# One store for both heads' sums, one transfer per part of the maxima rows, later ScalarE splits, other order of the first stacks

**Profiler page.** How to read it: one execution, slowest core, us unless ns; L and a number is a source line. 1 busy time by engine, 2 the same in 40 slices (tenths; PEclk the granted TensorE clock), 3 DMA queues, 4 the chain that set the end, 5 groups by cost and what they waited for, 6 DMA issues and landing times. The chain is left out here.

```text
span 529.4 us, 7159 instructions
## 1 busy us (share of the span) xinstructions
PE 441.1 (83%) x2276; PEld 263.0 (50%) x2276; DVE 376.4 (71%) x1054; ACT 255.8 (48%) x359; POOL 193.9 (37%) x265
## 2 busy tenths in 40 slices
PE   1988861875949989888999989998997779889996
PEld 1654540443425545544554545455452657468764
DVE  6899783883628878785878878787795457756542
ACT  1413031023537778756877767766667141333210
POOL 0946753832306544463446534563241100000000
PEclk9959666555769999998999999999998789869999
DMA  9625897726466766677667667673111400000001
GB/s 209 165 77 182 249 291 244 173 62 168 106 167 167 183 189 200 171 178 185 186 184 210 171 182 207 191 200 90 41 31 31 110 1 0 2 0 21 20 1 40
DMA packets 32165, 69.96 MB, mean 132 GB/s; under 512 B 7736, under 2 KB 14840, under 8 KB 28288
## 3 DMA queue, kind: packets, MB, share of 16 engines
q1 hardware_dynamic: 31088, 68.77, 47.3%
q10 hardware_dynamic: 1040, 0.74, 0.6%
HBM read 17.78 MB, written 19.92 MB: 71 GB/s over the span
## 5 line engine op out<-in xcount | busy, mean ns | idle before, releaser
L858 ACT ACTIVATE probs<-st_ps 128x1024 f32<-128x1024 f32 x192 | 151.9, 826 | 72.1 <-PE st_ps L1025 69.9
L1006 PE MATMUL bank<-k_st,q_st 120*128 120x512 f32 (+3 forms) x384 | 140.2, 420 | 23.7 <-DVE causal_sb L903 13.3
L916 DVE CUSTOM_DVE_ANT_0 bank<-bank,causal_sb 128x256 f32<-128x256 f32 (+3 forms) x256 | 122.7, 507 | 33.6 <-PE bank L1006 33.6
L1025 PE MATMUL st_ps<-q_st,k_st 122*128 122x512 f32 (+3 forms) x384 | 111.5, 376 | 23.3 <-DMA q_st<-nmax 19.5
L1006 PEld LDWEIGHTS bank<-k_st,q_st 120*128 120x128 f32 x384 | 75.1, 205 | 109.1 <-DVE mx_part L916 55.4
L920 DVE TENSOR_REDUCE mx_part<-bank 128x1 f32<-128x512 f32 x128 | 87.6, 684 | 33.7 <-PE bank L1006 33.5
L828 POOL TENSOR_SCALAR_AFFINE_SELECT probs<-probs 128x256 f32<-128x256 f32 (+1 forms) x128 | 56.7, 459 | 97.9 <-ACT probs L858 97.8
L1046 PE MATMUL bank<-probs,v_st 128*16 128x512 f32 (+3 forms) x768 | 89.8, 517 | 0.0
L1025 PEld LDWEIGHTS st_ps<-q_st,k_st 122*128 122x128 f32 x384 | 64.8, 197 | 37.7 <-DMA q_st<-nmax 21.5
L165 POOL TENSOR_TENSOR raw<-raw,xnT2r 80x512 fp32r<-80x512 f32 x32 | 40.0, 1279 | 7.5 <-ACT xnT2r L157 7.5
L157 ACT ACTIVATE xnT2r<-num 80x1024 fp32r<-80x1024 f32 x16 | 16.7, 1052 | 40.7 <-DMA num<-parts 36.3
(11 more groups left out here) (185 smaller groups left out, 525.7 us busy)
## 6 DMA issues: line engine op xcount, KB each, us to landing
q_st<-xnT2r SPq DMA_DIRECT2D x32, 320.0 KB
k_st<-xnT2r SPq DMA_DIRECT2D x32, 320.0 KB
parts<-with_cos SPq DMA_DIRECT2D x32, 256.0 KB, 4.0
attended<-av SPq DMA_DIRECT2D x64, 128.0 KB, 4.3
num<-parts SPq DMA_DIRECT2D x8, 640.0 KB, 5.9
raw<-parts SPq DMA_DIRECT2D x8, 640.0 KB, 5.7
q_st<-num SPq DMA_DIRECT2D x8, 320.0 KB
k_st<-num SPq DMA_DIRECT2D x8, 320.0 KB
```

The source lines that it names most:

```text
L858: nc.scalar.activation(probs[:, m % NPT, :, 0:w], st_ps[m % 2][:, :, 0:w], ACT.Exp, scale=SCALE).then_inc(s_ex, 1)
L916: nc.vector.tensor_tensor_reduce(out=ps[:, 0:n], in0=ps[:, 0:n], in1=causal_sb[:, TB - n:TB], scale=1.0, scalar=NEG, op0=ALU.add, op1=ALU. ...
L1006: nc.tensor.matmul(s_ps[e % SRING][:, 0:n], q_st[k % RING][0:SR, h, t * P:(t + 1) * P], k_st[k % RING][0:SR, h, c * TB:c * TB + n], start= ...
L1025: ins = nc.tensor.matmul(st_ps[m % 2][:, h, 0:w], k_st[k % RING][0:SM, h, kb * P:(kb + 1) * P], q_st[k % RING][0:SM, h, q0:q0 + w], start= ...
```

**Timings so far.**

| what | value |
|---|---|
| time, median of 3 runs | 535.04 us (531.24 to 535.27) |
| the profiled execution's own time | 531.16 us |
| its span | 529.4 us |
| busy: PE, DVE, ACT, POOL | 83%, 71%, 48%, 37% |
| 100 to 130 us: PE busy, granted PE clock | 6.91, 9.57 and 7.05 of 10 us each, 0.50 |
| 130 to 150 us: PE busy, granted PE clock | 6.67 and 5.97 of 10 us each, 0.57 and 0.94 |
| 170 to 250 us: PE, DVE, ACT busy, DMA share | 74.03, 61.62, 57.30 of 80 us, 0.68 |
| 250 to 330 us: PE, DVE, ACT busy, DMA share | 76.22, 64.50, 60.22 of 80 us, 0.69 |

**Task.**

```python
q = jnp.concatenate([q_content, q_rope], axis=-1)
k = jnp.concatenate([k_content, k_rope], axis=-1)
scores = jnp.einsum('bhqd,bhkd->bhqk', q, k) * scale
scores = jnp.where(causal[None, None], scores, -jnp.inf)
attn = jax.nn.softmax(scores, axis=-1)
out = jnp.einsum('bhqk,bhkd->bhqd', attn, v)
...
x = x + _L0_attn_ref(xn, ...) + _L0_ffn_ref(xn, ...)
xn = _layernorm(x, axis=-1)
x = x + _L1_attn_ref(xn, L1_attn_W) + _L1_ffn_ref(xn, ...)
```

**Patch.**

- `rows` writes both heads with one transfer per part: two transfers for a pair in place of four.
- The store of a half of the sums is one transfer for both heads in place of two; `attended` has its first two axes swapped for it. The counts of the semaphores follow.
- In the steady part `split_hi` stands at items 9 and 10 in place of 6 and 7.
- In the first block `split_hi` of pair 0, its `split_lo`, `stack_hi` and `stack_lo` come some items later, and `split_hi` of pair 1 moves into the second block.
- At the start of the second block SP issues `stack_lo(1)` before `load_raw(2)`, and the rows of ones for slots 1 to 3 after `stack_hi(2)`. In pair 0 the maxima rows go ahead of `stack_hi(3)`, and `stack_lo(3)` follows the first store; ACT and POOL split pair 3 at later items.

```diff
@@ -40,7 +40,7 @@
 LEAD = 4
 ASLOTS, CSLOTS = 4, 3
 SUM_AT = (1, 3)
-HI_AT = (6, 7)
+HI_AT = (9, 10)
 
 F32, F32R, BF16 = mybir.dt.float32, mybir.dt.float32r, mybir.dt.bfloat16
 ALU = mybir.AluOpType
@@ -88,7 +88,7 @@
 
 def build(nc, a, out):
     parts = nc.dram_tensor("parts", [B * H, 2, QK, T], F32, kind="Internal").ap()
-    att = nc.dram_tensor("attended", [B * H, T // TB, P // 2, TB], F32, kind="Internal").ap()
+    att = nc.dram_tensor("attended", [T // TB, B * H, P // 2, TB], F32, kind="Internal").ap()
 
     with ExitStack() as ctx:
         def sb(name, shape, dt=F32):
@@ -300,9 +300,9 @@
                         load_raw(sp, 1)
                         sp.wait_ge(s_init, 1)
                         ones_rows(sp, 0)
-                    if i == 10:
+                    if i == 13:
                         stack_hi(sp, 0)
-                    if i == 12:
+                    if i == 14:
                         stack_lo(sp, 0)
 
                 for i in range(ASLOTS):
@@ -409,10 +409,8 @@
                                 values[:, 2 * (tb // 2) + half, 4 * (tb % 2):4 * (tb % 2) + 4, :],
                                 bank[tb % 2][:, :].rearrange("p (t f) -> p t f", f=P)[:, :, half * 64:half * 64 + 64], ACT.Copy)
                         ins.then_inc(s_vs, 1)
-                    if i in (9, 10):
-                        split_hi(act, 0, i - 9)
-                    if i in (14, 15):
-                        split_hi(act, 1, i - 14)
+                    if i in (11, 12):
+                        split_hi(act, 0, i - 11)
 
             @block.vector
             def _(dve):
@@ -513,8 +511,8 @@
                         dve.wait_ge(s_sdb, 1)
                         nc.vector.reciprocal(rsb[:, :], sdb[:, :]).then_inc(d_ch, 1)
                         dcount[0] += 1
-                    if i in (10, 11):
-                        split_lo(dve, 0, i - 10, 2)
+                    if i in (13, 14):
+                        split_lo(dve, 0, i - 13, 2)
                 rotate(NR - 1)
 
             @block.tensor
@@ -621,7 +619,7 @@
         def load_attended(sp, b):
             for qb in range(2):
                 for par in range(2):
-                    heads = att[b * H:(b + 1) * H, qb, :, :]
+                    heads = att[qb, b * H:(b + 1) * H, :, :]
 
                     sp.dma_start(den[qb * 64:(qb + 1) * 64, b, par, :],
                                  heads[:, par * 32 + HD, :].rearrange("h (c q) -> h c q", q=P)).then_inc(s_at[b], 16)
@@ -747,37 +745,38 @@
 
             def rows(sp, g2, par, r):
 
-                for h in range(2):
-                    for part in range(2):
-                        sp.dma_start(q_st[r][SR + part:SR + part + 1, h, :].bitcast(F32).rearrange("p (t q) -> p t q", q=P),
-                                     nmax[h * BT:(h + 1) * BT, par, part, :].bitcast(F32)).then_inc(s_row[par], 16)
+                for part in range(2):
+                    sp.dma_start(q_st[r][SR + part:SR + part + 1, :, :].bitcast(F32).rearrange("p h (t q) -> p (h t) q", q=P),
+                                 nmax[:, par, part, :].bitcast(F32)).then_inc(s_row[par], 16)
 
             @block.sync
             def _(sp):
                 stack_hi(sp, 1)
+                stack_lo(sp, 1)
                 load_raw(sp, 2)
-                for r in range(1, RING):
-                    ones_rows(sp, r)
-                stack_lo(sp, 1)
                 sp.wait_ge(s_nl, 1)
                 rows(sp, 0, 0, 0)
                 stack_hi(sp, 2)
+                for r in range(1, RING):
+                    ones_rows(sp, r)
                 load_raw(sp, 3)
                 stack_lo(sp, 2)
 
                 def pair(g):
                     if g == 0:
-                        stack_hi(sp, 3)
                         load_raw(sp, 4)
                     if g + 1 < NG:
                         sp.wait_ge(s_nl, g + 2)
                         rows(sp, 0, (g + 1) % 2, (g + 1) % RING)
-                    if g + 3 < NG:
+                    if g == 0:
+                        stack_hi(sp, 3)
+                    if 0 < g < NG - 3:
                         stack_lo(sp, g + 3)
                     for qb in range(2):
                         sp.wait_ge(s_pvf, 2 * g + qb + 2)
-                        for h in range(2):
-                            sp.dma_start(att[2 * g + h, qb, :, :], av[h * 64:(h + 1) * 64, qb, :]).then_inc(s_av[qb], 16)
+                        sp.dma_start(att[qb, 2 * g:2 * g + 2, :, :].rearrange("h p t -> (h p) t"), av[:, qb, :]).then_inc(s_av[qb], 16)
+                        if g == 0 and qb == 0:
+                            stack_lo(sp, 3)
                         if qb == 0 and g + 5 < NG:
                             load_raw(sp, g + 5)
                         if qb == 0 and g + 4 < NG:
@@ -787,13 +786,13 @@
                     pair(g)
 
                 for qb in range(2):
-                    sp.wait_ge(s_av[qb], 32 * (NG // 2) + 32)
+                    sp.wait_ge(s_av[qb], 16 * (NG // 2) + 16)
                 sp.wait_ge(s_ldl[2], 32 * RING)
                 load_attended(sp, 0)
                 for g in range(3 * RING, NG):
                     pair(g)
                 for qb in range(2):
-                    sp.wait_ge(s_av[qb], 32 * NG + 32)
+                    sp.wait_ge(s_av[qb], 16 * NG + 16)
 
             @block.gpsimd
             def _(pool):
@@ -833,8 +832,10 @@
                         for j in range(NI):
                             if ITEMS[j][1] >= 4 * ITEMS[j][0]:
                                 clear_later(u, r, j)
-                            elif u * RING + r + 3 < NG:
+                            elif 0 < u * RING + r < NG - 3:
                                 split_lo(pool, u * RING + r + 3, j - 4, 4)
+                            if (u, r) == (0, 0) and j >= 8:
+                                split_lo(pool, 3, j - 8, 4)
                             if last and (r, j) == SUM_AT:
                                 sum_numerators(pool, 0)
                         if not last:
@@ -860,11 +861,12 @@
 
                 def evacuate(u, k, qb):
                     act.wait_ge(s_pv, u * (RING * NI) + k * NI + (4 if qb == 0 else NI) + NPT)
-                    act.wait_ge(s_av[qb], 32 * (u * RING + k + 1))
+                    act.wait_ge(s_av[qb], 16 * (u * RING + k + 1))
                     nc.scalar.activation(av[:, qb, :], pv_ps[:, :], ACT.Copy).then_inc(s_pvf, 1)
 
-                for h in range(2):
-                    split_hi(act, 2, h)
+                for g in (1, 2):
+                    for h in range(2):
+                        split_hi(act, g, h)
                 for j in range(LEAD):
                     exps(0, 0, j)
 
@@ -876,8 +878,8 @@
                                 evacuate(u, r, 0)
                             if not (last and k == RING):
                                 exps(u, k, jj)
-                            if (u, r) == (0, 0) and j < 2:
-                                split_hi(act, 3, j)
+                            if (u, r) == (0, 0) and j in (3, 4):
+                                split_hi(act, 3, j - 3)
                             if j in HI_AT and u * RING + r + 4 < NG:
                                 split_hi(act, u * RING + r + 4, j - HI_AT[0])
                             if last and (r, j) == STD_AT:
@@ -895,8 +897,8 @@
 
                 nc.vector.memset(credit[:, 0:1], 0.0).then_inc(s_pv, NPT)
                 for i in range(2):
-                    nc.vector.memset(credit[:, 1 + i:2 + i], 0.0).then_inc(s_av[i], 32)
-                    nc.vector.memset(credit[:, 3 + i:4 + i], 0.0).then_inc(s_row[i], 64)
+                    nc.vector.memset(credit[:, 1 + i:2 + i], 0.0).then_inc(s_av[i], 16)
+                    nc.vector.memset(credit[:, 3 + i:4 + i], 0.0).then_inc(s_row[i], 32)
 
                 nc.vector.memset(mx_part[:, :, :, :], NEG).then_inc(s_set, 1)
                 nc.vector.memset(pv_ps[:, :], 0.0).then_inc(s_pvf, 1)
@@ -931,7 +933,7 @@
                     turned_ps = s_ps[turned_entry(u * RING + k) % SRING][0:2 * BT, 0:P]
                     dve.wait_ge(s_mT, u * RING + k + 1)
 
-                    dve.wait_ge(s_row[par], u * (64 * RING // 2) + 64 * (k // 2) + 64)
+                    dve.wait_ge(s_row[par], 32 * ((u * RING + k) // 2) + 32)
                     nc.vector.tensor_scalar(nmax[:, par, 0, :], turned_ps, -1.0, None, ALU.mult).then_inc(s_nh, 1)
                     dve.wait_ge(s_nh, u * RING + k + 1)
                     nc.vector.scalar_tensor_tensor(out=nmax[:, par, 1, :], in0=turned_ps, scalar=-1.0,
@@ -1018,7 +1020,7 @@
                     w = (qb + 1) * TB - q0
                     m = k * NI + j
                     if j == 0:
-                        pe.wait_ge(s_row[k % 2], u * (64 * RING // 2) + 64 * (k // 2) + 128)
+                        pe.wait_ge(s_row[k % 2], 32 * ((u * RING + k) // 2) + 64)
                     if not (isinstance(u, int) and u * RING * NI + m < 2):
```

**After the run.** Slower: a run takes 3.5% more time than it did.

The changed kernel takes 552.84 us (549.54 to 554.23, four runs) where the kernel before takes 534.27 us: a ratio of 1.0348, 95% interval 1.0284 to 1.0413. It is slower by 18.6 us, outside the predicted range of 519 to 536 us and on the other side.

A forecast was written before the change was run, and what follows sets the result against it. PE sets the pace between 100 and 420 us, with 28.6 us of transfer waits as the ceiling. Gains of 3 us (steady part) and 5 us net (start) sum to 8 us: 527 us, range 519 to 536 us.

The forecast's parts named there:

- The two shifts nearly cancel, so I count only 3 us of the 12.6.: Steady part: rows issued up to 2.7 us earlier, stack some 2.7 us later; 3 us won of 12.6 us row waits.
- The rival named: Later split pushes stacks and rows queued behind, 1 us more in each of 12 pairs: 547 us; slower by over 1%: 0.10.
- gave back 8 us: Start of second block: 8 us off the 13 us gain, for pair 3's late stack and pair 1's later split.
- pair 3's late stack: Start of second block: this stack is now late, part of the 8 us given back.
- The start of the second block: 5 us net gained.: Reordering at the start wins 13 us of waits, of which 8 us are given back: net 5 us.
- The 6.9 us wait for pair 1's rows: Start: pair 1's maxima rows, issued behind a whole stack before, now go ahead of it, so the 6.9 us go.
- the 5.9 us: Start: PE's 5.9 us wait, taken as one for a stack, of which half was expected to go.
- The wait for pair 1's stack: Start: this 3.2 us wait goes, as the stack no longer stands behind a load and the ones rows.

**Why the prediction missed.**

The prediction was 527 us, range 519 to 536 us, faster by over 1% with a chance of 0.64. Measured were 552.84 us against 534.27 us.

**The main cause.** ScalarE splits each pair's q and k at items 9 and 10 in place of 6 and 7. The transfers of the stack wait for it in SyncE's queue, SyncE stands 31.8 us before them between 170 and 390 us (0.7 us before), and the stores, `load_attended` and the maxima rows queue up behind. With the splits put back at items 6 and 7 from pair 1 on and all else as changed, the kernel took 535.81 us in place of 552.84 us: 17.0 us. With the later splits alone added to the kernel before, 551.78 us against 532.07 us: 19.7 us.

**What bounds the stage.** The prediction held that PE sets the pace and that the waits for maxima rows and stacks are what can move the time. That held: putting the splits back cut the row waits from 22.7 to 10.1 us, 12.6 of the 17.0 us.

**The clock was not in the sum.** The prediction priced a wait at its own length. In the traces PE's granted clock falls to 0.50 about the longer waits: after the wait of 6.2 us two matmuls took 1.22 us that took 0.73 us one pair earlier. From 170 to 390 us the kernels measured:

| kernel | PE's waits, us | granted clock |
|---|---|---|
| before | 12.6 for rows | 0.99 |
| changed | 22.7 for rows | 0.96 |
| changed, splits back at 6 and 7 | 10.1 for rows | 0.98 |
| before, with the merged transfers alone | 9.1 for rows | 1.00 |
| before, with the later splits alone | 26.1 for rows | 0.96 |
| changed, stack issued behind the rows | 31.2, none for rows | 0.86 |

By estimate the clock adds 0.02 x 220 = 4.4 us, good to 2 us or so, to the 12.6 us of waits, which fits the 17.0 us. No run changed the clock alone, so its share stays an estimate.

**"The two shifts nearly cancel, so I count only 3 us of the 12.6."** This is the step that failed. The prediction saw both shifts: the stack later by an estimated 2.7 us (measured 2.4 us: it starts 3.6 us ahead of the maxima in place of 6.0 us), and SyncE's queue shorter by the merged transfers. It set one against the other by time of issue. On the chip the merged transfers are worth 9.5 us alone (524.69 us against 534.18 us, with what they gain at the start) and the later splits cost 17.0 us, so the net is 7.5 us lost where 3 us were counted as gained. In the stretch from 170 to 390 us alone, where the 12.6 us of row waits were to shrink by 3, they grew to 22.7 us. The traces show two reasons beside the clock. One is that the shortening shrinks as soon as the queue is blocked: two row transfers took 2.41 us of SyncE behind the late stack, and 1.19 us with free queues. The other is one place that was not looked at: after pair 11 the eight transfers of `load_attended` stand between the late stack and the rows, those rows were issued 8.7 us late, and PE waited 6.2 us for them, against 1.6 us before.

**The rival named.** The prediction's strongest other way was this mechanism, 1 us more in each of 12 pairs, 547 us. Its mechanism was right: the row waits grew by 10.1 us between 170 and 390 us. It held neither the clock nor the first block, and its time of 547 us was still too low. The chance of 0.10 for slower by over 1% was far too low: the trace before already showed nine waits for rows between 170 and 390 us, with PE at 94% between 170 and 330 us, so a delay of the stack had nowhere to hide.

**The first block was not costed at all.** The prediction gave back 8 us for pair 3's late stack and pair 1's later split, but did not read SyncE's queue at the end of the first block. There pair 0's stack now stands between the last projected stores, which left SyncE at 98.7 us in place of 88.6 us, and the second block cannot start before they have landed. With the first block alone put back the kernel took 544.39 us: 8.4 us. That run puts back the splits of this block as well, so the stack's place in the queue is the cause by the timelines and not by a run of its own.

**The start of the second block: 5 us net gained.** This was wrong too. The 6.9 us wait for pair 1's rows did go, as predicted, and the 5.9 us, which the prediction took for a wait for a stack and the profile puts down to nothing it shows, fell to 1.07 us, more than the half that was counted. The wait for pair 1's stack stayed (3.5 us), as pair 1's split now runs only in the second block; with the first block alone put back it was 1.4 us. A 3.8 us wait for the rows of ones is new and was not foreseen, and pair 3's late stack, which was foreseen, costs 5.1 us, by a path that was not: ScalarE's split of pair 4 stands 6.07 us for it, and an exponential that PE needs stands behind that split. Net the new order is worth nothing that can be measured: with both costly parts undone the kernel took 526.54 us, and with the merged transfers alone 524.69 us.

**The sum by runs**: -9.5 (merged transfers) + 17.0 (splits) + 8.4 (first block) + 1.9 (order at the start, as what is left between the last two kernels named, within their noise) = 17.8 us, against 18.6 us measured.

**What to carry to other kernels.**

When a producer is moved later, follow the queue that waits for it: what stands behind that wait, how large the transfers are that go ahead of a small urgent one, and when the small one is due. Costs and gains in one issue queue are not to be set against each other by issue time alone; each needs its own run, as a bundle can hide a gain of 9.5 us under losses of 25 us. An engine's own order is such a queue too: a split that waits for its buffer holds up every exponential behind it. When the profile names a transfer that the waiting instruction does not need, look at what its code waits for. At the end of a stage, what counts is when the last store leaves the queue, so look twice at whatever is issued for the next stage among the last stores.

**What the runs showed of the hardware.**

- The time SyncE spends on issuing the same transfers depends on what is in flight: two row transfers took 1.19 us when nothing stood in front of them and 2.41 us behind a stack.
- A row transfer of 8 KB lands 1.8 us after its issue with free queues, and up to 6.9 us after it behind 1.3 MB of stack. The Trainium skill, page "SBUF — State Buffer", section "The DMA setup-cost knee", states a roughly fixed cost of about 2 us for every transfer whatever its size; the 1.8 us agree.
- PE's granted clock was 1.00 from 372 to 376 us, fell during a wait of 6.2 us, was 0.50 (1.2 GHz) from 378 to 382 us, and was 1.00 again from 386 us. Two matmuls of 122x512 took 1.22 us at the lower level and 0.73 us at the higher.
- Two stores of sums in place of four and two row transfers in place of four for each pair, with the same bytes, gained 9.5 us of 534.18 us; the waits for rows account for 4.4 us of it, and the clock rose with them (0.65 to 0.70 from 100 to 170 us).
